# Fifteen small loads after the stores of each tile, in a kernel of pairwise products

**Profile.** One profiled execution on the slowest core, in us unless ns is written; L12 is line 12 of the kernel. 1 busy time (PEld: TensorE's weight loads), 2 busy tenths in 40 slices (PEclk: granted clock), 3 DMA queues, 4 the chain that ended last, 5 costly groups with the idle time before them and its releaser, 6 DMA issues.

```text
span 104.0 us, 499 instructions; the slowest of 8 cores (102.4 to 104.0 us)
## 1 busy us (share of the span) xinstructions
PE 24.2 (23%) x160; PEld 20.1 (19%) x160; DVE 70.8 (68%) x66; ACT 11.6 (11%) x29; POOL 0.7 (1%) x6
## 2 busy tenths in 40 slices
PE   0289999999920000000000000000000000000000
PEld 0158888888920000000000000000000000000000
DVE  0029999999999999999999999999990000000000
ACT  4133244443320000000000000000000000000000
POOL 2000000000000000000000000000000000000000
DMA  2999999999999999999999999989989999999860
GB/s 47 265 265 369 413 367 357 325 347 360 357 366 351 358 356 357 343 351 340 368 351 375 346 376 358 384 294 384 377 301 400 372 317 356 362 348 362 321 268 13
DMA packets 3170, 34.66 MB, mean 333 GB/s; under 512 B 352, under 2 KB 480, under 8 KB 1888
## 3 DMA queue, kind: packets, MB, share of 16 engines
q1 hardware_dynamic: 3168, 34.64, 95.5%
HBM read 2.13 MB, written 32.51 MB: 333 GB/s over the span
## 4 chain that ended last, share of the span: by engine, by line
DVE 56%; DMA 16%; issue 1%; DVEq 1%; SPq 0%
DVE products L250 56%; DMA out<-products 9%; DMA W_x_sb<-x 6%; DVEq L87 1%; SPq L139 0%
## 5 line engine op out<-in xcount | busy, mean ns | idle before, releaser
L250 DVE TENSOR_TENSOR products<-xw_sb,x_sb 128x1984 f32<-128x1984 f32 (+30 forms) x31 | 35.3, 1214 | 0.0
L250 DVE TENSOR_TENSOR products<-xw_sb,W_x_sb 128x896 f32<-128x896 f32 (+27 forms) x30 | 31.1, 1115 | 0.0
L183 PE MATMUL xw_ps<-W_x_sb,xT_sb 64*128 64x64 f32 x124 | 15.4, 424 | 0.0
L183 PEld LDWEIGHTS xw_ps<-W_x_sb,xT_sb 64*128 64x128 f32 x124 | 13.9, 325 | 2.6 <-issue 2.3
L250 DVE TENSOR_TENSOR products<-xw_first,W_x_sb 128x960 f32<-128x960 f32 (+3 forms) x5 | 4.6, 964 | 7.1 <-PE xw_first L183 5.9
L213 ACT COPY xw_sb<-xw_ps 128x256 f32<-128x256 f32 (+2 forms) x18 | 5.3, 346 | 9.6 <-PE xw_ps L183 9.6
L206 ACT COPY xT_sb<-xT_ps 128x512 f32<-128x512 f32 (+2 forms) x10 | 5.0, 501 | 8.1 <-PE xT_ps L169 8.1
L169 PE MATMUL xT_ps<-identity,W_x_sb 128*128 128x128 f32 x16 | 4.7, 435 | 4.8 <-DMA W_x_sb<-W_x 4.3
L169 PE MATMUL xT_ps<-identity,x_sb 128*128 128x128 f32 x16 | 4.5, 433 | 0.0
L169 PEld LDWEIGHTS xT_ps<-identity,W_x_sb 128*128 128x128 f32 x16 | 2.8, 214 | 5.3 <-issue 4.3
L169 PEld LDWEIGHTS xT_ps<-identity,x_sb 128*128 128x128 f32 x16 | 2.9, 216 | 0.5
## 6 DMA issues: line engine op xcount, KB each, us to landing
out<-products SPq DMA_DIRECT2D x1, 4480.0 KB, 24.2
out<-products SPq DMA_DIRECT2D x1, 4352.0 KB, 25.6
out<-products SPq DMA_DIRECT2D x2, 2112.0 KB, 13.5
out<-products SPq DMA_DIRECT2D x1, 4160.0 KB, 21.0
out<-products SPq DMA_DIRECT2D x1, 2880.0 KB, 18.0
out<-products SPq DMA_DIRECT2D x1, 2368.0 KB, 13.1
out<-products SPq DMA_DIRECT2D x1, 2240.0 KB, 14.7
out<-products SPq DMA_DIRECT2D x1, 1568.0 KB, 9.9
```

The lines of the kernel that those rows point to most:

```text
L183: done = nc.tensor.matmul(to, xT_sb[s % 2][rows, m, :], W_sb[rows, :], start=True, stop=True)
L250: last = nc.vector.tensor_tensor(products[:, place:place + n, :], one.to_broadcast([LANES, n, E]), x_sb[t][:, j:j + n, :], ALU.mult)
```

**Timings so far.**

| | before |
|---|---|
| median time, all runs | 106.54 us |
| span of the profiled execution, slowest core | 104.0 us |
| spans of the eight cores | 102.4 to 104.0 us |
| VectorE busy | 70.8 us (68%) |
| TensorE matmul busy | 24.2 us (23%) |
| share of sixteen DMA engines' time, load and store queue | 95.5% |
| HBM read, written | 2.13 MB, 32.51 MB |
| mean DMA rate over the span | 333 GB/s |

**Computes.**

```python
r_x = normal(2048, 32, 64), float32      # B, F, E
W = normal(64, 64) / 8

def reference(r_x, L0_rec_W):
    def _L0_rec_ref(x, W):
        B, F, E = (1024, 32, 64)
        f = x.shape[1]
        i_idx, j_idx = jnp.triu_indices(f, k=1)
        xw = jnp.einsum('bfe,ed->bfd', x, W)
        return xw[:, i_idx, :] * x[:, j_idx, :]
    return _L0_rec_ref(r_x, L0_rec_W)
```

**Patch.** After the loop over the stores of each tile, the sync engine issues fifteen loads of x into a new buffer `probe_sb`, which nothing reads: load k takes feature k of the first k + 1 rows, 256 bytes a row. Each has a semaphore of its own. After the waits for the stores of tile 1, the sync engine waits for all thirty.

```diff
 ALIGN = 256
+PROBES = 15
...
         identity = sb("identity", [LANES, LANES])
 
+        probe_sb = sb("probe_sb", [LANES, 2, PROBES, E])
+
         xT_sb = [sb(f"xT_sb{n}", [LANES, TWOS, LANES]) for n in range(2)]
...
         stored = [[sem(f"stored{t}_{c}") for c in range(len(chunks[t]))] for t in range(TILES)]
 
+        probed = [[sem(f"probed{t}_{k}") for k in range(PROBES)] for t in range(TILES)]
+
...
                     q = slice(cuts[t][c], cuts[t][c + 1])
                     sp.dma_start(out_tiles[t, :, q, :], products[:, q, :]).then_inc(stored[t][c], 16)
+                for k in range(PROBES):
+
+                    sp.dma_start(probe_sb[0:k + 1, t, k, :], x_tiles[t, 0:k + 1, k, :]).then_inc(probed[t][k], 16)
 
 
             for c in range(len(chunks[-1])):
                 sp.wait_ge(stored[-1][c], 16)
+            for t in range(TILES):
+                for k in range(PROBES):
+                    sp.wait_ge(probed[t][k], 16)
```

**Forecast.** The prediction took the output stores on the one DMA queue to bound the kernel. It added 1.0 us in the middle and 1.0 us at the end to 106.54 us, giving 108.5 us, range 106.8 to 111.0.

**Effect.** New time over old: 1.0184, so slower.

| | before | with the change |
|---|---|---|
| median, first measurement | 106.54 us (106.25 to 106.83) | 107.91 us (107.64 to 108.19) |
| ratio, first measurement | | 1.0184, 95% interval 1.0135 to 1.0234 |
| median, measured again with more runs | 105.96 us | 108.71 us |
| ratio, measured again | | 1.0269, 95% interval 1.0203 to 1.0334 |
| span of the slowest core in the profile | 104.0 us | 106.4 us |

The kernel is slower by 1.4 us in the first measurement, which has two runs of each kernel, and by 2.8 us in the second; the first interval lies on both sides of 2%, the second just above it. The last two lines say where that is in the span: the last store lands when it did, and what follows it takes 2.1 us longer. The landings in this table are the last update of the store's semaphore on each core, averaged over the eight cores.

The account below looks back on a forecast made before the run.

Parts of the forecast that it names:

- The stores bind the kernel, and a backlog hides the issues: Sync engine after each tile: 30 issues of 0.33 to 0.38 us cost nothing, hidden by 8 to 10 us of backlog.
- fully busy to 101 us: Sixteen DMA engines, before the change: fully busy from 30 us to 101 us at about 350 GB/s.
- The bytes do not matter, the number of small packets and completions does: Load and store queue: 2 x 30 KB take under 0.2 us; low-numbered engines carry up to 15 packets and completions each.
- 0.07 us for a load on the busiest engine: DMA queue: estimated cost of each small load on the busiest engine, as completions overlap.
- 1.0 us for the loads in the middle: Loads after tile 0: 1.0 us of work on the busiest engine, which it carries to the end.
- that way out: Loads after tile 0: the other engines may leave the busiest one bandwidth to catch up; no size given.
- 1.0 us for the loads at the end: Behind the last store: fifteen more loads and thirty more waits, part hidden before the store's semaphore, 1.0 us more.
- Thirty more waits: Sync engine at the end: thirty more waits must be passed, counted within the 1.0 us at the end.
- The strongest way to the other side: Middle and end: each load holds its engine about 0.15 us, nothing hidden, 4.5 us, 111.0 us; slower was given 0.48.

**Why the prediction was right in size and wrong in its parts.**

The main cause of the outcome: fifteen small loads stand behind the last store, each ends with a completion of its own, and the completions land one after another, 0.16 to 0.18 us apart, while the sync engine waits for them. The last store lands at 103.0 us as it did (102.9 us before); the span ends 2.58 us after that landing instead of 0.46 us. With the second fifteen loads cut to one row each, an eighth of their packets, the kernel took 108.24 us, 2.2 to 2.7% over before, as with the change measured again (2.7%); with the second fifteen doubled, 111.19 us, 0.17 to 0.19 us for each further load; with them joined into one load of the same 30 KB, 106.50 us.

The steps of the prediction:

- **The stores bind the kernel, and a backlog hides the issues.** Right, though "fully busy to 101 us" is a mean over 23 us: before the change the DMA share was 0.66 from 99 to 101 us, as the engines do not end together. Fifteen issues took 5.3 us (5.0 to 5.7 were forecast), from 44.2 and from 79.4 us, the next store was issued 0.6 us later and landed 0.1 us later on the mean, and the last store landed at the same time as before.
- **The bytes do not matter, the number of small packets and completions does.** Half right. The bytes do not, but neither do the packets: fifteen loads of one row cost as much as fifteen loads of 1 to 15 rows. What is counted is completions that follow each other on one engine, so the number of loads. In the trace, the last of the fifteen loads had its first completion 2.1 us ahead of the first load's, so the loads do not queue behind each other as wholes.
- **0.07 us for a load on the busiest engine.** Too small by more than half. It was an estimate read from nothing better than that small stores already complete without a dip in the rate below 340 GB/s. That rate was a mean over 6 us, in which one slice of 2.6 us moved 325 GB/s, and the smallest of those stores, 224 KB, still has 14 KB for each of sixteen engines between two completions. With 256 bytes between them the completions came 0.16 to 0.18 us apart.
- **1.0 us for the loads in the middle.** This term missed. With the loads after tile 0 alone the kernel took 106.15 us against 105.89 us, ratio 1.003 (0.999 to 1.006). The hold is there (the longest packet of the next store took 2.2 to 2.7 us instead of 1.2 us), but it is absorbed before the end. The prediction named that way out and charged the full term all the same. How far it is absorbed depends on how much is still to come: issued ahead of the last store, some 10 us before the end, the second fifteen came with a landing of that store 1.0 us later (0.6 us of it behind the third store of the tile), and the kernel took 106.86 us against 105.89 us.
- **1.0 us for the loads at the end.** This term was mis-sized: the tail grew by 2.1 us. From first to last landing there are 14 steps, 2.5 us; the first load landed 0.34 us before the last store, which hides that much and leaves 2.1 us. The prediction saw 2.4 us without data between 101.2 us and the last store's semaphore at 103.6 us, and let them hide about half. They were not empty: the window in which nothing seemed to move counts a packet where it starts, and the store's last packet ran from 101.79 to 103.08 us, 0.47 us before its semaphore. Nor did the row of small completions fit ahead of that semaphore: on the slowest core the first load's completion came at 103.40 us, one step of 0.18 us behind a completion of the store at 103.22 us, and each further one a step later; on the other seven cores, too, the first load landed one step behind a completion of the store.
- **Thirty more waits.** Nearly free. Each passed 17 ns after its landing, and with all thirty kept but the second fifteen loads issued ahead of the last store, the span ended 0.55 us after that store's landing, where it was 0.46 us before the change.

So the forecast of 2.0 us more, 108.5 us, lay between the two measurements (1.4 and 2.8 us more) by luck, by two errors that cancel: a middle term that is hardly there, and an end term half of its real size. The strongest way to the other side, 0.15 us a load, had the price of a load nearly right; it charged it twice where only the second group pays.

What stays open is what sets the step, and why it is 0.18 us on the even cores and 0.16 us on the odd ones. The Trainium skill ("DMA: Bandwidth & Descriptors", section "Anatomy of one DMA — SWDGE (gpsimd) path") says of DMAs issued by GpSimd that the semaphore is updated only once the last byte is confirmed in the target memory, and puts the update itself at about 100 ns. The loads here are issued by the sync engine; the order agrees with their trace, where the landings follow the last packet by up to 2.4 us. Whether each load's 0.16 to 0.18 us is spent on such a confirmation or on the update was not separated here.

**What to carry to other kernels.**

Count the DMAs that stand behind the last large store, not their bytes: each small one cost 0.16 to 0.19 us here, fifteen cost 2.1 us of span, and with them joined into one load the kernel was 0.5% (0.2 to 0.9%) over before, the loads after tile 0 included. Small DMAs that must be issued belong as early in the queue as possible; with 45 us of stores behind them fifteen were nearly free, with one store behind them they cost 0.6 to 1 us. When the DMA share falls to zero and the span goes on, look at the landings and not at the packets; and before a stretch is called empty, look when its last packet ended, as the windows count a packet where it starts.

**What the runs showed of the hardware.**

- A row of small loads on one queue lands at a median pitch of about 0.18 us on cores 0, 2, 4 and 6 and 0.16 us on cores 1, 3, 5 and 7, with one row a load or with up to fifteen, in groups of fifteen and of thirty, and behind a large store (ahead of one, a few steps are longer: 0.19 to 0.20 us on the mean). The records of their packets, 18 ns and 9 ns, do not show it.
- The longest packet of the store behind such a row is recorded with 3.1 to 3.6 us, where without the row it is at most 1.8 us for 34,816 bytes, and with 2.2 to 2.7 us, where it is at most 1.2 us for 23,040 bytes. In the windows this looks like busy DMA engines: on core 0 the DMA share was 1.00 from 54 to 60 us behind the loads after tile 0, and 1.03 from 88 to 95 us behind those ahead of the last store.
- A load of k rows, k from 1 to 15, added k data packets and k completions, 480 in all for the thirty loads. Its semaphore had k updates at the landing and one 0.4 to 0.9 us after the issue.
